# ScalarE asks for the next function's table at four places where it waits, in a kernel of two attentions and eight experts

## The chip, the cores and the metric

The kernel runs on one core of a Trainium2 chip. The metric is the device time of one execution in microseconds (us). Five engines take part: TensorE (PE in the profile; PEld is its weight load), VectorE (DVE), ScalarE (ACT), GpSimd (POOL) and SyncE (SP), which here only issues transfers.

## The reference, cut to what matters

Three blocks follow each other on `x` of 2 x 256 rows of 256. Of each, the functions that ScalarE computes are what the change touches.

```python
x = x + _L0_xattn_ref(_layernorm(x), ctx_512, ctx_512, ...)   # 16 heads, 4096 keys
x = x + _L0_attn_ref(_layernorm(x), ...)                      # masked, with feature sums
x = x + _L0_ffn_ref(_layernorm(x), ...)                       # attention, then experts
...
def _layernorm(x, axis=-1, eps=1e-05):
    return (x - m) / jnp.sqrt(v + eps)
...
# in _L0_attn_ref, behind its heads
QK_lse = logsumexp(l_scores, axis=-1, keepdims=True)
g_log_norm = jnp.log(jnp.clip(global_out_cumsum[..., None] - gqk_sum, 1e-24)) + global_scale
log_norm = jnp.logaddexp(QK_lse, g_log_norm)
g_prime_scale = jnp.exp(global_scale - log_norm)
...
# in _L0_ffn_ref
src = _rmsnorm(x + _gqa(x, ...), norm1_w)      # x * rsqrt(mean(x * x) + 1e-06)
probs = jax.nn.sigmoid(src @ gate_w)           # picks 2 of 8 experts for each row
h = jax.nn.gelu(jnp.einsum('ecd,edf->ecf', padded_x, w1), approximate=False)
return _rmsnorm(src + moe, norm2_w)
```

## The kernel before

The order of every engine is written out by hand: each engine has a list of instructions and counting semaphores between them. The rows are kept as four tiles of 128 rows, which the code calls R; a half `r` is two of them.

The program is a row of blocks. At the end of a block all engines meet at a barrier, and none starts the next before the last has come. The blocks are: the first attention (lines 411 to 875, some 457 us), the masked attention (`attention(True)`, with `lead_act` as ScalarE's part ahead of its loop), a short block that combines the two sums of the masked attention and projects them (line 1716), the attention of the last block (`attention(False)`), and the experts (line 1880).

ScalarE evaluates a function out of a table that it holds for one set of functions at a time. The compiler puts an instruction `ACT_TABLE_LOAD` ahead of an activation whose function is not in the table that is held. Copy, Identity and Square get no load of their own anywhere in this program. The kernel already has two small activations that are there for their table alone: line 602 (Exp, in the first attention) and line 1046 (Exp, in `lead_act`). Each takes one column of `ve` and writes one column of `rec`.

The names that the steps of the prediction touch:

- `lead_act`: `rows_T_act(act, 1, 0)` and `(1, 1)` copy the turned attention output from PSUM into `lnT` (line 935). TensorE waits for each with `s_rowsT_read` before it projects two row tiles (`project_pe`, line 941), and between the projections it turns the eight tiles of the next weights (`weights_T_pe`, line 1102). ScalarE copies these out (line 1042). Ahead of the fifth copy stands `ln_act(act, 1, 0)`, the square root of the row variances (line 922), for which VectorE waits with `s_std` (line 915) before it norms the rows (line 917) that TensorE turns next (line 928) for the query, key and value product (line 1108).
- The end of the masked loop: at i = 8 ScalarE does `exps(7, 1)` (line 1524, the last Exp), at i = 9 `outputs(7)` (line 1515, four copies). In the next block it waits for `c_ln1`, which VectorE raises behind line 1722, does two Ln (lines 1765 and 1766), waits for `c_ln1` again (raised behind line 1731) and does three Exp (lines 1768 to 1770).
- The experts' start: two square roots of `ln_act(act, 3, r)`, and behind the second the gate's four Sigmoid (line 2067), for which VectorE waits at line 1954.
- The end: behind the last `high_part` (line 2082) ScalarE waits for `m_sum` (VectorE's sums, line 2035), squares two row tiles (line 2096), and takes the square root of their means (`ln_act(act, 4, 0)`, line 922), and then the same for the second half. VectorE waits for each root (line 1877), scales the rows, adds them to `X`, and SP stores the half (line 1890).

Of the kernel before, what the change touches and what calls it, by code (L numbers as in the profile page):

```python
# [12 lines left out]
ACT = mybir.ActivationFunctionType  # L13
# [9 lines left out]
NG = B * H // GH  # L23
# [78 lines left out]
def build(nc, t_in, out):  # L102
# [4 lines left out]
    with ExitStack() as ctx:  # L107
# [24 lines left out]
        onesf = sb("onesf", [P, P])  # L132
# [5 lines left out]
        ve = sb("ve", [P, RT])  # L138
# [33 lines left out]
        rec = sb("rec", [P, 2, GH])  # L172
# [747 lines left out]
        def ln_act(act, n, r):  # L920
            act.wait_ge(s_var, 2 * n + r)
            act.activation(sd[:, RH[r]], ve[:, RH[r]], ACT.Sqrt).then_inc(s_std, 1)  # L922
# [9 lines left out]
        def rows_T_act(act, n, r):  # L932

            act.wait_ge(s_rowsT, 2 * n + r + 1)
            act.activation(lnT[:, :, 2 * P * r:2 * P * r + 2 * P], LB[r].rearrange("p (k n) -> p k n", k=KT),  # L935
                           ACT.Copy).then_inc(s_rowsT_read, 1)
# [73 lines left out]
        def half_squares(b, side, q):  # L1010
            return ps[:, LOG_BANKS[b][side][q], H * M:H * M + H]
# [15 lines left out]
        def logs_out_act(act, b, side):  # L1027

            for q in range(2):
                act.wait_ge(s_logs, 4 * b + 2 * side + q + 1)  # L1030
                act.activation((fk if side == 0 else fq)[b][:, q, :, 0:M], log_bank(b, side, q), ACT.Copy)
                act.activation(halfsq[side][:, 2 * b + q, :], half_squares(b, side, q), ACT.Copy).then_inc(s_logs_read, 1)

        def lead_act(act, copy_T):
            rows_T_act(act, 1, 0)
            rows_T_act(act, 1, 1)
            for w in range(8):
                if w == 4:
                    ln_act(act, 1, 0)
                act.wait_ge(s_wT, w + 1)  # L1040
                o = wqkvT[:, :, P * w:P * w + P] if w < 6 else woT2[:, :, P * (w - 6):P * (w - 6) + P]
                act.activation(o, WB[w % 2][:, 0:2 * P].rearrange("p (k n) -> p k n", k=KT),
                               ACT.Copy).then_inc(s_wT_read, 1)
            rows_T_act(act, 2, 0)
            ln_act(act, 1, 1)
            act.activation(rec[:, 0, 0:1], ve[:, 0:1], ACT.Exp)
            high_act(act, 0, False, 1)
            rows_T_act(act, 2, 1)
            high_act(act, 1, False, 2)
            for side in range(2):  # L1050
                rows_out_act(act, 0, side)
            logs_out_act(act, 0, 0)
            copy_T(act, "K", 0)
            features_exp(act, 0, 1)
            high_act(act, 2, False, 3)
            features_exp(act, 0, 0)
            high_act(act, 3, False, 4)
            for side in range(2):
                rows_out_act(act, 1, side)
            copy_T(act, "Q", 1)  # L1060
            copy_T(act, "K", 1)
            for side in range(2):
                logs_out_act(act, 1, side)
# [84 lines left out]
        def attention(masked):  # L1148
# [75 lines left out]
            with nc.Block() as block:  # L1224
                if masked:
                    @block.gpsimd
                    def _(pool):
                        lead_pool(pool)
# [289 lines left out]
                @block.scalar  # L1518
                def _(act):
                    def exps(g, k):  # L1520
                        act.wait_ge(*after("a_st", 2 * g + k + 1))
                        if g >= 1:
                            act.wait_ge(*after("a_pv", 2 * g - 1 + k))
                        act.activation(PTn[:, k, :], ps[:, 4:6, :], ACT.Exp, scale=SCALE).then_inc(ts["a_exp"], 1)  # L1524

                    def features_high(g):

                        n = use_no["F", g]
                        act.wait_ge(*after("a_t", n + 1))
                        act.activation(FH.rearrange("p a n -> p (a n)"), bank(n), ACT.Identity,  # L1530
                                       bias=small_eps).then_inc(ts["a_fh"], 1)

                    if masked:
                        lead_act(act, copy_T)
                        for i in range(1, NG + 2):
                            g, o = i - 1, i - 2
                            has_g = 0 <= g < NG
                            if has_g:
                                features_high(g)
                                copy_T(act, "QT", g)  # L1540
                                exps(g, 0)
                            if i + 1 < NG:
                                copy_T(act, "Q", i + 1)
                            if o >= 0:
                                outputs(act, o)
                            if has_g:
                                exps(g, 1)
                            if i + 1 < NG:
                                copy_T(act, "K", i + 1)
                            if i in (2, 3):  # L1550
                                features_exp(act, 1, F_SIDES[i - 2])
                    else:
                        copy_T(act, "Q", 0)
                        copy_T(act, "K", 0)
                        for i in range(NG + 2):
                            g, o = i - 1, i - 2
                            has_g = 0 <= g < NG
                            if has_g:
                                exps(g, 0)
                            if o >= 0:  # L1560
                                sums_out(act, o)
                            if i + 1 < NG:
                                copy_T(act, "Q", i + 1)
                                copy_T(act, "K", i + 1)
                            if has_g:
                                exps(g, 1)
# [313 lines left out]
        with nc.Block() as block:  # L1880
# [166 lines left out]
            @block.scalar  # L2047
            def _(act):
                rows_T_act(act, 5, 0)
                rows_T_act(act, 5, 1)  # L2050

                def squares(R):
                    act.wait_ge(s7["m_h_rows"], R + 1)
                    act.activation(acc[:, R, :], lnx[:, R, :], ACT.Square, accum_out=ss[:, R:R + 1]).then_inc(s7["m_squares"], 1)  # L2054

                squares(0)
                squares(1)
                ln_act(act, 3, 0)
                rows_T_act(act, 6, 0)
                rows_T_act(act, 6, 1)  # L2060
                squares(2)
                squares(3)
                ln_act(act, 3, 1)
                for R in range(RT):
                    act.wait_ge(s7["m_lg"], R // 2 + 1)
                    act.wait_ge(s7["m_rs"], R // 2 + 1)
                    act.activation(pr[:, R, :], LG_[R], ACT.Sigmoid, scale=rs[:, R:R + 1]).then_inc(s7["m_sg"], 1)
                act.wait_ge(s7["m_rankT"], 1)
                act.activation(rankT[0:E, :], RT_, ACT.Copy).then_inc(s7["m_rankT_read"], 1)
                for b, (lo, hi) in enumerate(BATCH):  # L2070
                    act.wait_ge(s7["m_gathered"], b + 1)
                    for k in range(KT):
                        act.activation(sT[:, lo:hi, k, :], GB_[b][k][:, 0:(hi - lo) * CAP].rearrange("p (e n) -> p e n", n=CAP),
                                       ACT.Copy).then_inc(s7["m_slots"], 1)

                def high_part(n):
                    t = AFTER[n]
                    act.wait_ge(s7["m_y"], n + 1)
                    act.wait_ge(s7["m_ws"], LAST_OF[t] + 1)
                    if n >= 2:  # L2080
                        act.wait_ge(s7["m_out"], n - 1)
                    act.activation(yx[:, n % 2, 0, :], YB_[n % 2], ACT.Copy,
                                   scale=ws[:, t:t + 1]).then_inc(s7["m_y_high"], 1)

                for e in range(E + 1):
                    if e < E:
                        for u in range(2):
                            act.wait_ge(s7["m_h"], 2 * e + u + 1)
                            act.activation(hT[:, e, 2 * u:2 * u + 2, :], UP[u].rearrange("p (f n) -> p f n", f=2),
                                           ACT.Gelu).then_inc(s7["m_g"], 1)  # L2090
                    for n in DOWNS[e]:
                        high_part(n)
                for r in range(2):
                    for R in (2 * r, 2 * r + 1):
                        act.wait_ge(s7["m_sum"], r + 1)
                        act.activation(lnx[:, R, :], acc[:, R, :], ACT.Square,  # L2096
                                       accum_out=ss[:, R:R + 1]).then_inc(s7["m_sum_squares"], 1)
                    ln_act(act, 4, r)
# [165 lines left out]
```

## Time and profile before

| what | value |
| --- | --- |
| median of 3 runs | 761.75 us |
| lowest and highest of these | 758.65, 769.56 us |
| the profiled execution's own time | 761.92 us |
| its span, first to last instruction | 760.2 us |
| mean granted clock of TensorE, of full speed | 0.928 |
| busy share of the span | PE 91%, DVE 67%, ACT 59%, POOL 12% |
| table loads on ScalarE | 11 |

The busy shares are means over blocks that have different limits. In the first attention TensorE is busy nearly without a break; in the masked attention's last part, in the short block and at the experts' end it idles while VectorE and ScalarE hand small results to each other. What one table load is worth is therefore read where it stands, in the timeline of its own stretch, and not from ScalarE's 59%.

### The profile page before, as it was taken

What the parts mean: (1) busy time and instruction counts of PE and PEld (TensorE: products, weight loads), DVE (VectorE), ACT (ScalarE), POOL (GpSimd) and SP (SyncE); (2) the same over time, 40 slices, a digit from 0 to 9 for tenths busy, and PEclk for the clock granted to TensorE, in tenths of its full rate; (3) what the DMA queues carried; (4) which work ended last, traced back from release to release, by engine and by line L of the source; (5) the groups of instructions that cost most, each with busy time, mean ns of one, the idle gap of its engine ahead of it and who ended that gap; (6) DMA issues with size and microseconds to landing.
All of it is one profiled execution on the core that took longest, in us unless ns stands there. A gap on an engine that the chain in (4) does not pass through costs nothing. (4 is left out here: it accounts for less than half of the span.)

```text
span 760.2 us, 14905 instructions
## 1 busy us (share of the span) xinstructions
PE 688.4 (91%) x6006; PEld 432.4 (57%) x6006; DVE 507.9 (67%) x949; ACT 450.0 (59%) x656; POOL 93.0 (12%) x164
## 2 busy tenths in 40 slices
PE   5887999999999999999999898899996679769995
PEld 3553455555555555556555455676663545459883
DVE  5688698877788868787898104748663667661223
ACT  2522587777777877777777894534554236532222
POOL 1203310012110023100006200100000100020000
PEclk9987699999999999999999999959997869967998
DMA  8788045356326633664370000050000060000000
GB/s 288 149 126 144 9 60 67 52 75 84 42 44 85 84 43 43 85 84 56 43 135 2 2 2 1 0 206 32 1 2 1 0 221 2 14 3 1 1 1 28
DMA packets 23868, 44.04 MB, mean 58 GB/s; under 512 B 8824, under 2 KB 17272, under 8 KB 20916
## 3 DMA queue, kind: packets, MB, share of 16 engines
q1 hardware_dynamic: 22840, 42.30, 31.1%
q8 instruction: 48, 0.79, 0.4%
q10 hardware_dynamic: 960, 0.79, 0.4%
q14 instruction: 20, 0.16, 0.1%
HBM read 17.13 MB, written 0.52 MB: 23 GB/s over the span
## 5 line engine op out<-in xcount | busy, mean ns | idle before, releaser
L660 DVE TENSOR_REDUCE mx<-ps 128x1 f32<-128x512 f32 x448 | 282.5, 685 | 58.5 <-PE ps L772 57.8
L594 ACT ACTIVATE PT<-ps 128x1024 f32<-128x1024 f32 x256 | 259.7, 1024 | 60.6 <-PE ps L790 60.0
L806 PE MATMUL ps<-PT,Vg 128*32 128x256 f32 x2048 | 160.8, 392 | 0.9 <-issue 0.7
L772 PE MATMUL ps<-stack,QSx 48*128 48x512 f32 x512 | 137.7, 509 | 5.3 <-DVE mx L666 4.0
L790 PE MATMUL ps<-QTx,stack 50*128 50x256 f32 x1024 | 113.6, 288 | 4.8 <-ACT QTx L615 2.5
L790 PEld LDWEIGHTS ps<-QTx,stack 50*128 50x128 f32 x1024 | 104.3, 189 | 21.8 <-ACT PT L594 8.3
L772 PEld LDWEIGHTS ps<-stack,QSx 48*128 48x128 f32 x512 | 55.1, 189 | 105.0 <-DVE mx L660 56.8
L806 PEld LDWEIGHTS ps<-PT,Vg 128*32 128x32 f32 x2048 | 42.3, 108 | 36.7 <-ACT PT L594 2.2
L1524 ACT ACTIVATE PT<-ps 128x1024 f32<-128x1024 f32 x32 | 32.8, 1025 | 31.8 <-PE ps L1352 31.6
L1578 DVE TENSOR_REDUCE Qg<-ps 128x2 f32<-128x512 f32 x64 | 41.1, 683 | 13.8 <-PE ps L1328 13.3
L666 DVE TENSOR_REDUCE mx<-ps 128x2 f32<-128x1024 f32 x32 | 37.4, 1218 | 4.6 <-PE ps L772 4.5
L500 POOL CAST kpt<-kr 128x512 fp32r<-128x512 f32 x24 | 14.6, 608 | 194.1 <-ACT kr L611 194.1
L627 ACT ACTIVATE Vg<-ps 128x256 f32<-128x256 f32 x64 | 21.1, 382 | 26.8 <-PE ps L831 26.8
L831 PE MATMUL ps<-wv,ctxT 128*128 128x128 f32 x256 | 35.7, 293 | 0.9 <-ACT ctxT L606 0.9
L831 PEld LDWEIGHTS ps<-wv,ctxT 128*128 128x128 f32 x256 | 31.7, 200 | 8.2 <-DVE mx L660 4.9
L1266 PE MATMUL ps<-identf,big 128*128 128x128 f32 x176 | 30.7, 309 | 4.1 <-PEq L1716 3.6
L501 POOL TENSOR_TENSOR kpt<-kr,kpt 128x512 f32<-128x512 f32 x24 | 30.7, 1279 | 1.9
L1266 PEld LDWEIGHTS ps<-identf,big 128*128 128x128 f32 x176 | 21.9, 156 | 10.2 <-DVE big L976 3.8
L826 PE MATMUL ps<-ctxT,wk 128*128 128x512 f32 x48 | 27.4, 681 | 0.0
L682 DVE RECIPROCAL rec<-ps 128x8 f32<-128x8 f32 x8 | 1.6, 202 | 36.1 <-PE ps L838 36.1
L611 ACT ACTIVATE kr<-ps,bkc 128x512 f32<-128x512 f32 x24 | 16.5, 687 | 15.5 <-PE ps L826 15.5
L1384 PE MATMUL ps<-PT,V 128*32 128x256 f32 x256 | 23.5, 440 | 0.9 <-issue 0.7
(284 smaller groups left out, 819.2 us busy)
## 6 DMA issues: line engine op xcount, KB each, us to landing
stack<-kpt SPq DMA_DIRECT2D x180, 128.0 KB, 4.6
ctxn<-in_ctx_dram SPq DMA_DIRECT2D x8, 512.0 KB, 11.1
ctxT<-in_L_ffn_w_dram SPq DMA_DIRECT2D x8, 512.0 KB, 7.4
big<-in_L_ffn_w_dram SPq DMA_DIRECT2D x8, 512.0 KB, 7.5
stack<-kpt SPq DMA_DIRECT2D x20, 64.0 KB, 3.0
kpt<-in_L_attn_Wqkv_w_dram SPq DMA_DIRECT2D x1, 768.0 KB, 4.9
X<-in_x_dram SPq DMA_DIRECT2D x1, 512.0 KB, 4.4
out_dram<-X SPq DMA_DIRECT2D x2, 256.0 KB, 2.1
```

The costliest lines, as they stand in the source:

```text
L501: pool.tensor_tensor(kl[:, sl], kr[:, i % 2, :], kh[:, sl], ALU.subtract).then_inc(s_k_parts, 1)
L594: act.activation(PTs[s % 4], ST[s % 2], ACT.Exp, scale=SCALE).then_inc(s_probs, 1)
L660: dve.tensor_reduce(mx[:, g % 2, u % 8, u // 8:u // 8 + 1], max_bank(n), AX.X, ALU.max).then_inc(s_max_reduced, 1)
L666: dve.tensor_reduce(mx[:, 0, u % 8 - 1:u % 8 + 1, u // 8], ps[:, at:at + 2, :], AX.X, ALU.max).then_inc(s_max_reduced, 2)
L772: pe.matmul(max_bank(n), QSx[t, g % 2, r // 2, :], stack[t, g % 2, r // 4, 512 * c:512 * c + 512], start=True, stop=True).then_inc(s_max_s ...
L790: return pe.matmul(ST[s % 2][:, tile, 256 * jj:256 * jj + 256], stack[rows, g % 2, jj, P * t:P * t + P], QTx[rows, g % 2, 2 * jj:2 * jj + ...
L806: mm = pe.matmul(ACC[32 * j:32 * j + 32, 0:L], Vg[:, g % 2, v0:v0 + 32], PTs[s % 4][:, L * j:L * j + L], start=(t == 0), stop=(t == SPG - 1))
L826: mm = pe.matmul(o, wk[:, P * half:P * half + P], ctxT[:, b, at:at + 512], start=True, stop=True)
L831: mm = pe.matmul(o[:, P * q:P * q + P], ctxT[:, b, P * t:P * t + P], wv[:, P * half:P * half + P], start=True, stop=True)
L1266: mm = pe.transpose(o[:, L * p + P * q:L * p + P * q + P], T[:, 2 * b + q, h:h + 2, :].rearrange("p h d -> p (h d)"), identf[:, :])
L1524: act.activation(PTn[:, k, :], ps[:, 4:6, :], ACT.Exp, scale=SCALE).then_inc(ts["a_exp"], 1)
L1578: dve.tensor_reduce(nmall[:, 2 * b + q, at:at + 3:2], bank_of(u), AX.X, ALU.max, negate=True).then_inc(ts["a_sr"], 1)
```

## The change

A helper `load_table` runs one activation of a given function on one column of `onesf` (ones) into one column of `rec`. It is called at four new places, and takes the place of the activation at line 1046. None of them has a wait of its own.

```diff
+        def load_table(act, function):
+
+            act.activation(rec[:, 0, 0:1], onesf[:, 0:1], function)
+
         def lead_act(act, copy_T):
+            load_table(act, ACT.Sqrt)
             rows_T_act(act, 1, 0)
             rows_T_act(act, 1, 1)
...
             ln_act(act, 1, 1)
-            act.activation(rec[:, 0, 0:1], ve[:, 0:1], ACT.Exp)
+            load_table(act, ACT.Exp)
...
                             if has_g:
                                 exps(g, 1)
+                            if i == NG:
+                                load_table(act, ACT.Ln)
                             if i + 1 < NG:
                                 copy_T(act, "K", i + 1)
...
                 ln_act(act, 3, 1)
+                load_table(act, ACT.Sigmoid)
                 for R in range(RT):
...
                     for n in DOWNS[e]:
                         high_part(n)
+                load_table(act, ACT.Sqrt)
                 for r in range(2):
```

No other engine's instructions change. ScalarE has 11 table loads before and 11 after; with the four new one-column activations its program is longer by four instructions. The changed kernel's lines are numbered some 5 to 9 higher behind each edit.

The first place is the start of the masked attention on ScalarE; the rows run from the branch into the block to the second square root. Before:

```order
L1518 UNCONDITIONAL_BRANCH
L935 ACTIVATE lnT<-ps 128x2x256 x2
L1042 ACTIVATE ctxT<-ps 128x2x128 x4
L922 ACT_TABLE_LOAD
L922 ACTIVATE sd<-ve 128x2
L1042 ACTIVATE ctxT<-ps 128x2x128 x2
L1042 ACTIVATE PT<-ps 128x2x128 x2
```

And now:

```order
L1523 UNCONDITIONAL_BRANCH
L1036 ACT_TABLE_LOAD
L1036 ACTIVATE rec<-onesf 128x1
L935 ACTIVATE lnT<-ps 128x2x256 x2
L1047 ACTIVATE ctxT<-ps 128x2x128 x4
L922 ACTIVATE sd<-ve 128x2
L1047 ACTIVATE ctxT<-ps 128x2x128 x2
```

The load has moved up over two copies of turned rows and four of turned weights; it now stands behind the branch that ends the barrier, ahead of the first copy.

The second place is ScalarE at the end of the masked attention and the start of the short block: the last Exp, the four output copies, the branches, and the two Ln. Before:

```order
L1524 ACTIVATE PT<-ps 128x1024
L1515 ACTIVATE kpt<-ps 128x68 x4
L1224 UNCONDITIONAL_BRANCH
L1762 UNCONDITIONAL_BRANCH
L1765 ACT_TABLE_LOAD
L1765 ACTIVATE Qg<-kpt 128x64
L1766 ACTIVATE Qg<-Qg 128x64
L1768 ACT_TABLE_LOAD
```

And now:

```order
L1529 ACTIVATE PT<-ps 128x1024
L1036 ACT_TABLE_LOAD
L1036 ACTIVATE rec<-onesf 128x1
L1520 ACTIVATE kpt<-ps 128x68 x4
L1229 UNCONDITIONAL_BRANCH
L1769 UNCONDITIONAL_BRANCH
L1772 ACTIVATE Qg<-kpt 128x64
L1773 ACTIVATE Qg<-Qg 128x64
L1775 ACT_TABLE_LOAD
```

The Ln load has moved over the barrier, ahead of the four copies. The Exp load behind the two Ln stays where it was.

The last place is ScalarE's end, from the last three `high_part` on. Before:

```order
L2082 ACTIVATE yx<-ps,Vg 128x256 x3
L2096 ACTIVATE lnx,Qg<-PT 128x256 x2
L922 ACT_TABLE_LOAD
L922 ACTIVATE sd<-ve 128x2
L2096 ACTIVATE lnx,Qg<-PT 128x256 x2
L922 ACTIVATE sd<-ve 128x2
```

And now:

```order
L2090 ACTIVATE yx<-ps,Vg 128x256 x3
L1036 ACT_TABLE_LOAD
L1036 ACTIVATE rec<-onesf 128x1
L2105 ACTIVATE lnx,Qg<-PT 128x256 x2
L922 ACTIVATE sd<-ve 128x2
L2105 ACTIVATE lnx,Qg<-PT 128x256 x2
```

The load has moved up over the two squares, to the place where ScalarE waits for VectorE's sums. At the fourth place, ahead of the Sigmoid, the load stands between the same two activations as before (the second square root and the first Sigmoid), and one one-column activation has been added behind it.

## Rows read from the trace of the kernel before

**Rows 1.** Groups by line on ACT: count | busy us, mean ns | idle before.
```profile
L922 ACT ACT_TABLE_LOAD x4 | 5.1, 1283 | 0.1
```

**Rows 2.** Timeline of ACT, short block: start us, us, what, [idle before <-releaser].
```profile
595.73 1.28 ACT L922 ACT_TABLE_LOAD   x1
599.36 0.20 ACT L922 ACTIVATE sd<-ve 128x2 f32<-128x2 f32 x1 [2.35 <-DVE ve L913]
```

**Rows 3.** Timeline of ACT, start of the masked attention.
```profile
459.55 1.08 ACT L935 ACTIVATE lnT<-ps 128x512 f32<-128x512 f32 x2 [2.65 <-PE ps L928]
...
464.49 0.66 ACT L1042 ACTIVATE ctxT<-ps 128x256 f32<-128x256 f32 x2 [0.88 <-PE ps L1102]
465.16 1.28 ACT L922 ACT_TABLE_LOAD   x1
466.46 0.20 ACT L922 ACTIVATE sd<-ve 128x2 f32<-128x2 f32 x1
466.57 0.64 ACT L1042 ACTIVATE ctxT<-ps 128x256 f32<-128x256 f32 x2
```

**Rows 4.** Timeline of PE and DVE in the same stretch.
```profile
458.91 0.06 DVE L1627 MEMSET Qg<- 128x1 f32 x1 [0.90 <-PEq L411]
...
460.29 2.04 PE L941 MATMUL ps<-wo,lnT 128*128 128x256 f32 x4 [0.34 <-ACT lnT L935]
...
465.79 0.17 DVE L913 TENSOR_SCALAR ve<-mv 128x2 f32<-128x2 f32 x1
465.81 1.03 PE L941 MATMUL ps<-wo,lnT 128*128 128x256 f32 x4
...
466.99 0.71 PE L1102 MATMUL ps<-identf,kpt 128*128 128x128 f32 x4
...
467.69 0.66 PE L928 MATMUL ps<-identf,lnx 128*128 128x128 f32 x4
...
469.03 5.43 PE L1108 MATMUL ps<-ctxT,lnT 128*128 128x512 f32 x16 [0.69 <-ACT lnT L935]
```

**Rows 5.** Busy time by window; the third number from the end is the granted clock.
```profile
459.00:460.00 1.00, 0.95 (x8) 0.71 (x7) 0.00 (x0) 0.45 (x1) 0.00 (x0) 1.00 0.03 8
460.00:463.00 3.00, 2.71 (x9) 2.26 (x10) 0.42 (x1) 0.84 (x3) 0.00 (x0) 0.50 0.00 0
463.00:464.00 1.00, 1.00 (x5) 0.85 (x5) 0.00 (x0) 0.56 (x2) 0.00 (x0) 0.79 0.00 0
```

**Rows 6.** Timeline of ACT and DVE, end of the masked attention and short block.
```profile
578.98 1.02 ACT L1524 ACTIVATE PT<-ps 128x1024 f32<-128x1024 f32 x1 [1.22 <-PE ps L1352]
...
583.96 0.58 ACT L1515 ACTIVATE kpt<-ps 128x68 f32<-128x68 f32 x4 [3.96 <-PE ps L1298]
584.82 1.28 ACT L1765 ACT_TABLE_LOAD   x1 [0.27 <-PEq L1224]
...
585.11 0.43 DVE L1722 TENSOR_TENSOR Qg<-Qg 128x16 f32<-128x16 f32 x4
586.12 0.31 ACT L1765 ACTIVATE Qg<-kpt 128x64 f32<-128x64 f32 x1
...
586.60 0.23 DVE L1726 SCALAR_TENSOR_TENSOR Qg<-Qg 128x64 f32<-128x64 f32 x1 [1.06 <-ACT Qg L1766]
...
587.78 0.22 DVE L1731 TENSOR_TENSOR Qg<-Qg 128x64 f32<-128x64 f32 x1
588.09 0.26 ACT L1768 ACTIVATE Qg<-Qg 128x64 f32<-128x64 f32 x1 [0.22 <-DVEq L1732]
...
592.64 1.11 PE L928 MATMUL ps<-identf,att 128*128 128x128 f32 x4 [8.71 <-DVE att L1746]
```

**Rows 7.** Timeline of ACT and DVE, start of the experts.
```profile
673.43 1.28 ACT L2067 ACT_TABLE_LOAD   x1
...
674.73 0.74 ACT L2067 ACTIVATE Qg<-ps,rs 128x8 f32<-128x8 f32 x4
675.50 0.18 DVE L1954 TENSOR_REDUCE Qg<-Qg 128x4 f32<-128x32 f32 x1 [0.37 <-ACT Qg L2067]
```

**Rows 8.** Timeline of ACT and DVE, end of the kernel.
```profile
748.64 0.47 ACT L2082 ACTIVATE yx<-ps,Vg 128x256 fp32r<-128x256 f32 x1 [2.63 <-PE ps L2213]
...
751.20 0.42 ACT L2096 ACTIVATE lnx<-PT 128x256 f32<-128x256 f32 x1 [2.08 <-DVE PT L2035]
...
752.12 1.28 ACT L922 ACT_TABLE_LOAD   x1
752.21 0.17 DVE L1875 TENSOR_SCALAR ve<-Qg 128x2 f32<-128x2 f32 x1 [0.45 <-ACT lnx L2096]
753.42 0.20 ACT L922 ACTIVATE sd<-ve 128x2 f32<-128x2 f32 x1
...
753.65 0.17 DVE L1877 RECIPROCAL rs<-sd 128x2 f32<-128x2 f32 x1 [1.27 <-ACT sd L922]
```

## The prediction

> **What bounds the kernel now.** I read the groups by line first: 11 loads of one length, 1283 ns [rows 1], 14.1 us in all. So the most that any placing of four of them can give is 4 x 1.30 = 5.2 us, 0.7% of the span. The question is which of the four are on the way to the end, and for how much. For that I read the timeline of each stretch, ScalarE beside the engine that waits for it.
>
> One thing has to be seen before the sum. A load has no wait of its own; the wait hangs on the activation behind it. In the short block a load runs from 595.73 to 597.01, and the square root behind it starts only at 599.36, when VectorE's variances are there [rows 2]. A load thus already runs inside the wait of its own activation, if ScalarE comes there early. It costs time only where ScalarE comes late, and moving it is worth only what it overhangs.
>
> **Place 1, the start of the masked attention.** The load runs from 465.16 to 466.44, the root starts at 466.46, and VectorE's variances were ready at 465.79 + 0.17 = 465.96 [rows 3, 4]. With a step of 0.02 the root could have started at 465.98, so the load overhangs by 466.46 - 465.98 = 0.48 us. That is what goes.
>
> What comes: the load now stands at the head of the block. VectorE starts there at 458.91, behind the barrier [rows 4]; I take the same instant for ScalarE. Its first copy of turned rows started at 459.55 [rows 3], so only 0.64 us of the 2.65 us of idle time ahead of that copy lies in this block; the rest is ahead of the barrier, where the load can't go. Load 458.91 to 460.19, one column at 460.21. A 0.20 us activation lets the next start 0.11 us after its own start (466.46 to 466.57 [rows 3]), so the copy starts at 460.32 in place of 459.55: 0.77 us late. TensorE waits for exactly this copy (460.29, 0.34 us idle before it [rows 4]) and is then busy with projections and turned weights until the fourth projection ends at 465.81 + 1.03 = 466.84. It idles 0.15 us for the fifth weight copy, held up by load and root, and goes on at 466.99 [rows 4]. After the change TensorE reaches that point at 467.61, and the root, at 465.98 + 0.77 = 466.75, with the weight copy 0.11 us behind it, is no longer late. So the shift there is 0.77 - 0.15 = 0.62 us. The normed rows, too, are late by only 0.29 us (466.75 against 466.46) while TensorE is late by 0.62, so TensorE sets the pace, through the turned rows at 467.69 into 5.43 us of products without a break [rows 4]. What is queued behind the load on ScalarE is thus just what TensorE needs first: **+0.6 us**.
>
> The clock bears on this. In this stretch the granted clock falls to 0.50 (the 1.2 GHz level) from 460 to 463 and is back at full (2.4 GHz) within 463 to 464 [rows 5], after the pauses between the blocks. The same four matmuls of a projection take 2.04 us at the low level and 1.03 us at the high one [rows 4]. If rise and fall stay at their instants while the work comes 0.77 us later, about half of that is paid back: +0.62 - 0.38 = +0.24. If they move along with the work it is +0.62. I take +0.6, since the clock after a longer pause has no row here, and keep +0.2 as the lower end.
>
> **Place 2, the end of the masked attention.** The last Exp ends at 580.00 and the output copies start at 583.96, after 3.96 us of idle time [rows 6]. Load and column (1.30 + 0.20 = 1.50 us) fit with 2.4 us to spare, so the new place costs nothing; without that cover it would be 1.4 us. What goes: the load from 584.82 to 586.10. VectorE's line 1722 ends at 585.11 + 0.43 = 585.54; from VectorE's line 1731 (ends 588.00) to the Exp that waits for it (588.09) a semaphore step takes 0.09 us [rows 6]. So Ln can start at 585.63 in place of 586.12: 0.49 us. The other 0.8 us of the load were hidden behind VectorE's own line 1720 and 1722. The Exp load behind the two Ln stays, and starts 0.49 us earlier; VectorE's chain from line 1726 waits for the second Ln and moves as well; so does the first Exp. Behind it VectorE works on alone until TensorE starts at 592.64 [rows 6]. **-0.5 us**; if the clock, low in the products behind it, rises at the same instant as before, half of it, -0.25.
>
> **Place 3, the Sigmoid.** The load starts at 673.43, behind the square root, and the Sigmoid right behind the load at 674.73 [rows 7]. The changed kernel has the load between the same two instructions, so nothing is won. The added column puts 0.11 us ahead of the first Sigmoid (0.20 at most), and VectorE waits for the Sigmoids (0.37 us idle at 675.50 [rows 7]): **+0.1 us**. The 11 us of waiting that ScalarE has later lie behind the Sigmoids and are of no use to them.
>
> **Place 4, the end.** The last `high_part` ends at 749.11, the first square starts at 751.20 after 2.08 us of idle time: 1.50 us fit. The old load runs from 752.12 to 753.40, and the root at 753.42 is waited for by VectorE (1.27 us idle [rows 8]). But VectorE's mean is ready at 752.21 + 0.17 = 752.38, so the root can start at 752.40 or so, 1.02 us earlier, with 1.28 us of load taken away. From there to the last store everything is a chain of small steps on ScalarE and VectorE: **-1.0 us**.
>
> **Sum.** +0.6 - 0.5 + 0.1 - 1.0 = -0.8 us on the profiled execution's own 761.92, which gives 761.1. That execution is 0.17 us above the median of the runs shown (761.75), which makes 761.0 on the median. The ends from the clock: +0.2 - 0.5 + 0.1 - 1.0 = -1.2 (760.6) and +0.6 - 0.25 + 0.2 - 1.0 = -0.45 (761.3).
>
> A rule speaks against taking 1.30 us for a load. The Trainium skill, ScalarE: Activation LUTs, section What ACT_TABLE_LOAD costs, gives 1283 ns for the load and some 1380 ns more for a drain, 2.66 us for every switch. The trace agrees on the first number and shows no second: the load at 465.16 begins as the copy ends (464.49 + 0.66 = 465.15), and the root follows it by 0.02 us [rows 3]. By the Trainium skill's figure place 1 would cost about 2 us, and place 4, where the 2.08 us would no longer cover it, would give 0.3 instead of 1.0: about +1.3 us in sum.
>
> **The rivals.**
> - *Slower, by the clock at place 1.* The late load lengthens TensorE's pause ahead of the first projection from 0.34 to 1.11 us, and the low clock lasts that much longer and more. For it: the low stretch begins where the pauses are [rows 5]. Against it: there are 0.95 us of work in the microsecond ahead, and the added pause is short. A microsecond at the low level does half the work of one at the high level, 0.5 us lost. A low stretch longer by its own 3.3 us costs 1.7, in sum +0.9: 762.7. It decides once the stretch is longer by 1.6 us. Chance 0.2.
> - *All four loads had been on the path* and all four waits hide them: -5.2 us, 756.6. The rows of places 1 to 3 speak against it, each by an engine that comes at its own time. Chance 0.05.
> - *It does nothing*: the loads do move, but the gain at the end is met by the delay at the head (place 1 at 1.4 us, if ScalarE leaves the barrier 0.8 us after VectorE). 761.75. Chance 0.15.
> - *A switch costs more than its load* (a drain that the rows don't tell, about 1.4 us more where a load has other work ahead of it). At place 1 the first copy would be 2.1 us late and place 4 would give 0.3: 763.1. Chance 0.03. This is what the Trainium skill's figure (ScalarE: Activation LUTs, above) comes to.
> - The forecast: 0.57.
>
> **How the numbers follow.** All cases lie between 756.6 and 763.1, within 0.7% of the median, far inside the 2% (15 us) that I take for about what a measurement of this kernel can tell from no change. The same kernel ran in 758.65, 761.75 and 769.56, so what lies in one median is mostly the kernel's own spread. Range 757.0 to 765.5: down to the case of full gain, up past the slow case by the 2 to 3 us by which a median of a few such runs may lie off. Two per cent either way needs a mechanism that none of the cases has; only the spread is left: faster 0.01, slower 0.02, same 0.97.
>
> **What would show it.** Place 1: the first copy into `lnT` starts about 1.4 us behind VectorE's memset in place of 0.64, the root has no load ahead of it, and the products of line 1108 start 0.6 us later counted from that memset. Place 2: a load at once behind the last Exp, the Ln about 0.7 us behind VectorE's first instruction of its block. Place 3: the first Sigmoid 1.4 us behind the load's start. Place 4: the root about 0.3 us behind the squares in place of 1.3, and the last store 1.0 us sooner after the sums. Wrong would be a first copy that is not late (ScalarE came to the block earlier), a root at the end that waits for something else for a microsecond, or a low clock stretch of another length in the first blocks, which would move the total by more than all four places.

## The result, and the profile after

The changed kernel takes 755.4 us (median of 14 runs, 750.98 to 758.71) against 761.88 us (14 runs of the kernel before beside it, 756.31 to 769.56). The ratio is 0.9907, with a 95% interval of 0.9880 to 0.9935: 6 to 7 us faster, less than 2%, but clear. That is more than the 5.2 us that four loads could give in all. 755.4 lies below the range 757.0 to 765.5. Here and below a ratio compares fast runs alone (those within 1.5% of the fastest run of their own kernel), and it is not the quotient of the two medians, which can lie up to 0.003 away.

The profiled execution took 753.54 us, its span is 751.7 us, and the mean granted clock is 0.942 (0.928 before). ScalarE does what the change says. The start of the masked attention, place 1, in the timeline of the changed kernel (the third row is VectorE's first instruction of the block, a memset, which serves below as the block's start; the rows of before are [rows 3, 4]):

```profile
458.46 1.28 ACT L1036 ACT_TABLE_LOAD   x1 [1.96 <-PEq L411]
458.50 1.07 PE L928 MATMUL ps<-identf,att 128*128 128x128 f32 x8 [1.51 <-PEq L411]
458.53 0.06 DVE L1634 MEMSET Qg<- 128x1 f32 x1 [0.90 <-PEq L411]
459.76 0.20 ACT L1036 ACTIVATE rec<-onesf 128x1 f32<-128x1 f32 x1
459.87 1.06 ACT L935 ACTIVATE lnT<-ps 128x512 f32<-128x512 f32 x2
460.59 2.05 PE L941 MATMUL ps<-wo,lnT 128*128 128x256 f32 x4 [1.02 <-ACT lnT L935]
...
466.96 0.20 ACT L922 ACTIVATE sd<-ve 128x2 f32<-128x2 f32 x1 [0.49 <-DVE ve L913]
...
469.96 0.70 PE L1113 MATMUL ps<-ctxT,lnT 128*128 128x512 f32 x1 [0.69 <-ACT lnT L935]
```

The load begins as the barrier opens, and the first copy into `lnT` comes 1.34 us behind VectorE's memset, in place of 0.64. TensorE's wait for it grew from 0.34 to 1.02 us.

ScalarE at the other three places (the timeline of the changed kernel; before: [rows 6 to 8]):

```profile
572.26 1.02 ACT L1529 ACTIVATE PT<-ps 128x1024 f32<-128x1024 f32 x1 [1.23 <-PE ps L1357]
573.30 1.28 ACT L1036 ACT_TABLE_LOAD   x1
574.60 0.20 ACT L1036 ACTIVATE rec<-onesf 128x1 f32<-128x1 f32 x1
575.88 0.58 ACT L1520 ACTIVATE kpt<-ps 128x68 f32<-128x68 f32 x4 [1.08 <-PE ps L1303]
577.54 0.31 ACT L1772 ACTIVATE Qg<-kpt 128x64 f32<-128x64 f32 x1 [1.08 <-DVEq L1731]
...
665.77 1.28 ACT L1036 ACT_TABLE_LOAD   x1
667.07 0.20 ACT L1036 ACTIVATE rec<-onesf 128x1 f32<-128x1 f32 x1
667.18 0.72 ACT L2075 ACTIVATE Qg<-ps,rs 128x8 f32<-128x8 f32 x4
...
741.19 0.47 ACT L2090 ACTIVATE yx<-ps,Vg 128x256 fp32r<-128x256 f32 x1 [2.63 <-PE ps L2222]
741.68 1.28 ACT L1036 ACT_TABLE_LOAD   x1
742.98 0.20 ACT L1036 ACTIVATE rec<-onesf 128x1 f32<-128x1 f32 x1
743.75 0.42 ACT L2105 ACTIVATE lnx<-PT 128x256 f32<-128x256 f32 x1 [0.56 <-DVE PT L2042]
...
744.96 0.20 ACT L922 ACTIVATE sd<-ve 128x2 f32<-128x2 f32 x1 [0.31 <-DVE ve L1882]
```

This is near what the steps had: the Ln starts 1.66 us behind the output copies in place of 2.16 (577.54 - 575.88 against 586.12 - 583.96), the first Sigmoid 1.41 us behind its load in place of 1.30, and the root at the end 1.21 us behind the first square in place of 2.22.

So where do the 8.5 us between the two spans (760.2 and 751.7) come from? The same events in both traces cut the span into pieces:

| stretch | before, us | after, us | difference |
| --- | --- | --- | --- |
| start to VectorE's memset (first attention) | 458.91 | 458.53 | -0.38 |
| to the first query, key and value product | 10.12 | 11.43 | +1.31 |
| to the start of the last masked Exp | 109.95 | 102.30 | **-7.65** |
| to the first Ln | 7.14 | 5.28 | -1.86 |
| to the last load ahead of the experts' root | 83.43 | 84.24 | +0.81 |
| to the first Sigmoid | 5.18 | 5.40 | +0.22 |
| to the last `high_part` | 73.91 | 74.01 | +0.10 |
| to the end of the span | 11.56 | 10.51 | -1.05 |

The gain sits in the 110 us of the masked attention, in which no instruction of any engine has changed but for the input of one one-column Exp. The windows show what has. The kernel before (the columns are those of [rows 5]: the window, its length, then busy time and, in brackets, count of instructions of TensorE, its weight loads, VectorE, ScalarE and GpSimd, then the granted clock, the DMA share and GB/s):

```profile
491.00:494.00 3.00, 1.01 (x9) 0.81 (x7) 2.93 (x7) 3.00 (x7) 1.73 (x2) 1.00 0.00 0
494.00:508.00 14.00, 13.25 (x55) 10.60 (x54) 5.00 (x7) 4.56 (x13) 1.19 (x1) 0.51 0.39 134
```

And the changed kernel:

```profile
463.00:466.00 3.00, 3.00 (x12) 2.54 (x11) 0.83 (x3) 1.11 (x3) 0.00 (x0) 0.50 0.00 0
466.00:467.00 1.00, 1.00 (x6) 0.79 (x5) 0.86 (x5) 0.47 (x3) 0.00 (x0) 0.85 0.00 0
492.00:494.00 2.00, 0.26 (x3) 0.03 (x1) 1.93 (x7) 2.00 (x6) 0.80 (x2) 1.00 0.00 0
494.00:508.00 14.00, 12.16 (x101) 9.61 (x105) 9.69 (x19) 8.50 (x19) 2.13 (x1) 1.00 0.54 195
```

Before, TensorE's clock is at its low level (1.2 GHz) from 494 to 508, and TensorE does 55 matmuls there; after, it stays at the high one (2.4 GHz) and does 101. Ahead of both lies the same pause of TensorE, 2 us long, in which it waits for ScalarE's squares of the turned queries and keys: 491.3 to 493.3 before, 492.3 to 494.3 after. At the head the low stretch is 3.4 us long before and 6.8 us after (it lasts into the window 466 to 467).

How much of the -7.65 us is this one stretch shows where ScalarE starts the first Exp of the masked attention, behind it. The timelines of the kernel before, of the changed one, and of a kernel of the experiments in which TensorE's pause is filled:

```profile
508.25 1.02 ACT L1524 ACTIVATE PT<-ps 128x1024 f32<-128x1024 f32 x1 [2.44 <-PE ps L1352]
503.27 1.02 ACT L1529 ACTIVATE PT<-ps 128x1024 f32<-128x1024 f32 x1 [1.14 <-PE ps L1357]
502.09 1.02 ACT L1527 ACTIVATE PT<-ps 128x1024 f32<-128x1024 f32 x1 [1.13 <-PE ps L1352]
```

From the first product to this Exp it is 39.22 us before (508.25 - 469.03) and 33.31 after (503.27 - 469.96): -5.91. The other 1.7 us fall where the kernel before has two further low stretches of 3.4 us that the changed kernel lacks, from 511.2 (0.3 us) and from 569.2 (1.5 us). Of the -1.86 us up to the first Ln, 0.5 are place 2. The rest goes with one more such stretch, from 579.5 to 582.9: the output copies start 4.98 us behind the last Exp's start before, and 3.62 after.

### The profile page after: what moved, and what is told of

The parts are those of the page before. It is cut to its first block and busy times, and to the rows that moved or that the text cites. A ratio compares the mean times of both kernels' runs of the same rounds, so it can differ in the third digit from the quotient of the medians.

```text
span 751.7 us, 14909 instructions
## 1 busy us (share of the span) xinstructions
PE 679.6 (90%) x6006; PEld 427.8 (57%) x6006; DVE 507.8 (68%) x949; ACT 450.5 (60%) x660; POOL 93.0 (12%) x164
## 5 line engine op out<-in xcount | busy, mean ns | idle before, releaser
L501 POOL TENSOR_TENSOR kpt<-kr,kpt 128x512 f32<-128x512 f32 x24 | 30.7, 1278 | 1.9
L1610 DVE TENSOR_TENSOR kpt<-ps,kr 128x384 f32<-128x384 f32 x32 | 16.9, 553 | 9.1 <-PE ps L1371 9.1
```

Source lines behind the costliest of these rows:

```text
L501: pool.tensor_tensor(kl[:, sl], kr[:, i % 2, :], kh[:, sl], ALU.subtract).then_inc(s_k_parts, 1)
```

## The experiments

Two questions had to be told apart: which of the four places brings the gain, and whether the clock's stretch behind the pause at 491 is the reason or an accident of two profiles. Every kernel was run beside the kernel before on the same chip; ratios are to it, with 95% intervals.

**Place 1 alone.** Only this line of the change (with the helper, through which the old one-column Exp of line 1046 now goes too):

```diff
         def lead_act(act, copy_T):
+            load_table(act, ACT.Sqrt)
             rows_T_act(act, 1, 0)
```

> Place 1 alone (the Sqrt load at the head of the masked attention), on the kernel before. Theory A, the later head changes where TensorE's low clock stretches fall behind it: most of the 6.5 us, ratio about 0.993, and the trace shows no low stretch between 490 and 510 us. Theory B, each place gives what its own rows say and the clock in the two profiles differed by chance: +0.6 to +1.3 us, ratio 1.001 or 1.002. Theory C, the gain comes from elsewhere (places 2 and 4 with what follows them): as B.

Measured: 756.63 us against 760.8, ratio 0.9940 (0.9904 to 0.9975). Place 1, the one for which the rows asked 0.6 us more, gains about 4 us alone. Its twelve runs lie in two groups, eight from 752.6 to 756.8 and four from 760.6 to 765.6; of the 35 runs of the kernel before beside it only one is under 757. The profile happens to be of the slowest of the twelve, and in it the clock does fall at 501, for 10 us; its block also starts 5.6 us later than in the profile of the kernel before (464.48 against 458.91), behind a first attention in which nothing was changed. The gain is theory A's; that the low stretch is gone, which theory A expected too, this trace does not show, and the faster runs have no trace.

**Place 2 alone.**

```diff
                                 exps(g, 1)
+                            if i == NG:
+                                load_table(act, ACT.Ln)
```

> Place 2 alone (the Ln load behind the last Exp of the masked attention). Theory A: -0.5 us, ratio 0.999 to 1.000. Theory C, the shorter pause between the masked attention and the short block keeps the clock up in the products behind it: -2 to -5 us, ratio 0.994 to 0.997. The Ln starts 0.5 us sooner behind the output copies in either.

Measured: 760.15 us, ratio 0.9990 (0.9965 to 1.0016). The interval holds the -0.5 us of theory A and excludes most of theory C. In its trace the Ln starts 1.67 us behind the output copies, 0.49 sooner than before.

**Place 4 alone.**

```diff
                     for n in DOWNS[e]:
                         high_part(n)
+                load_table(act, ACT.Sqrt)
```

> Place 4 alone (the last Sqrt load, in the wait for the sums). TensorE does nothing behind it, so its clock can't matter: -1.0 us by every theory, ratio 0.9987. A value of 0.995 or less would mean that the comparison itself has an offset that is no part of the mechanism.

Measured: 760.25 us, ratio 0.9997 (0.9971 to 1.0023). The whole is too small to be told from nothing; the trace has it:

```profile
747.24 0.47 ACT L2086 ACTIVATE yx<-ps,Vg 128x256 fp32r<-128x256 f32 x1 [2.63 <-PE ps L2218]
747.74 1.28 ACT L1036 ACT_TABLE_LOAD   x1
...
753.17 0.20 ACT L922 ACTIVATE sd<-ve 128x2 f32<-128x2 f32 x1 [1.16 <-DVE ve L1879]
```

From the last `high_part` to the second root it is 5.93 us, in place of 6.93 before (755.57 - 748.64): -1.00.

**The changed kernel without place 1.**

```diff
         def lead_act(act, copy_T):
-            load_table(act, ACT.Sqrt)
             rows_T_act(act, 1, 0)
```

> The changed kernel without place 1: places 2, 3 and 4. Theory A: -0.5 + 0.1 - 1.0 = -1.4 us, ratio 0.998. Theory B and C: as fast as the changed kernel or faster, ratio 0.990 to 0.993, since only the delay at the head is missing.

Measured: 760.13 us, ratio 0.9977 (0.9944 to 1.0009), where theory A has 0.998. The medians differ by 0.7 us. Without place 1 most of the gain is gone, and the low stretch from 494 to 508 is back (the window of this kernel):

```profile
494.00:508.00 14.00, 13.25 (x56) 10.60 (x54) 5.07 (x7) 4.90 (x14) 1.55 (x1) 0.52 0.35 122
```

The traces of place 2 and place 4 alone have it too (clock 0.55 and 0.51 in this window).

**A delay at the head that is no table load.** To the kernel before, with its loads where they were:

```diff
         def lead_act(act, copy_T):
+            act.activation(ptw[:, 0:1400], ptw[:, 0:1400], ACT.Copy)
             rows_T_act(act, 1, 0)
```

> The kernel before with one more copy on ScalarE at the head of the masked attention, 1400 columns of scratch onto themselves (1.35 us), and no table load moved. Theory A, the delay of TensorE's first projection is itself what changes the clock behind it: the first copy into lnT is 0.7 us late, the stretch of low clock from 494 to 508 is gone, -3 to -5 us, ratio 0.994 to 0.996, though the program only has more to do. Theory D, the table load's absence ahead of the root is what matters: +0.7 to +1.5 us, ratio 1.001 to 1.002.

Measured: 759.26 us against 760.27, ratio 0.9967 (0.9936 to 0.9999). The interval barely leaves 1 out, and the medians alone make it 0.9987, with runs of 764.0 and 764.6 among the twelve: a gain in the typical run is not shown. But the twelve reach down to 752.3 and 754.2, while the lowest of the 99 runs of the kernel before, over all the comparisons, is 755.85. The profiled one is the 752.3, 750.5 us of span, and it has no low stretch between 465 and 570, though there is more work on ScalarE and no load has moved:

```profile
456.73 1.37 ACT L1035 ACTIVATE PT<-PT 128x1400 f32<-128x1400 f32 x1 [1.98 <-PEq L411]
458.00 1.06 ACT L935 ACTIVATE lnT<-ps 128x512 f32<-128x512 f32 x2
```

```profile
488.00:512.00 24.00, 19.90 (x175) 14.26 (x173) 19.49 (x43) 12.21 (x25) 3.32 (x3) 1.00 0.51 186
```

So a delay that is no table load can take the low stretch away. How often it does was not traced; the gain is less than the 3 to 5 us expected, if there is one in the typical run.

**A longer delay at the head.** The same copy with 2900 columns.

> As head_copy with 2900 columns (2.60 us), which makes the first copy into lnT 1.9 us late. Theory A with a dependence on the instant: another delay gives another total; if only the length of the first low stretch counted (longer is enough), it would gain 2 to 4 us, ratio 0.995 to 0.997. Theory D: +1.9 to +2.7 us, ratio 1.0025 to 1.0035.

Measured: 762.59 us, ratio 1.0011 (0.9993 to 1.0029); all twelve runs lie at 760.2 or above. Its head stretch is 6.8 us long as in the changed kernel, and yet the clock falls again, at 500.6, for 10.2 us. A longer low stretch at the head is not what saves the time.

**The same delay 9 us later.**

```diff
+            act.activation(ptw[:, 0:1400], ptw[:, 0:1400], ACT.Copy)
             rows_T_act(act, 2, 0)
             ln_act(act, 1, 1)
```

> The kernel before with the same 1400-column copy 9 us later, ahead of the copy of the normed rows, where TensorE waits for it at full clock. It shifts all that follows by 1.2 us and leaves the head alone. If it is the shift of the later work against the clock's own instants that counts: no low stretch at 494, -3 to -5 us. If it is what the clock does at the head (its first low stretch, 3.4 us long before and 6.8 us after the change): low stretch at 495 as before, +1.2 us, ratio 1.0015.

Measured: 761.14 us, ratio 0.9982 (0.9951 to 1.0014). The interval reaches into the one expectation (0.994 to 0.996) and ends just beside the other (1.0015), so the time alone does not decide. Its twelve runs spread from 753.4 to 765.0; one lies below all 99 of the kernel before, and has no trace. The trace, of a run of 757.9, has the low stretch (491.7 to 505.3) as before.

**TensorE's pause filled.** To the kernel before, on TensorE alone:

```diff
+                        pe.wait_ge(s_v_read, 4)
+                        for n in range(14):
+                            pe.transpose(ps[:, 4, 0:P], identf[:, :], identf[:, :])
                         logs_pe(pe, 1, 0)
```

> The kernel before with 14 transposes of the identity on TensorE in its pause at 491.3 to 493.3 us, into a bank that the next products overwrite. If this pause is what brings the clock down at 494: no low stretch there, -5 to -7 us, ratio 0.991 to 0.994, without any change on ScalarE. If the low stretch has another cause: 0 to +0.3 us, ratio 1.000.

Measured: 754.18 us (753.16 to 755.17), ratio 0.9913 (0.9891 to 0.9935). The transposes run where the pause was, and the clock stays up behind them (timeline of TensorE, then the window):

```profile
490.92 1.69 PE L1429 MATMUL ps<-identf 128*128 128x128 f32 x14
493.07 0.56 PE L1137 MATMUL ps<-ctxT,PT 128*128 128x192 f32 x2 [0.46 <-ACT Vg L1025]
```

```profile
494.00:508.00 14.00, 12.43 (x121) 9.49 (x123) 9.66 (x22) 7.33 (x16) 0.95 (x1) 1.00 0.66 245
```

All six runs lie below every run of the kernel before, and none of the five kernels in which the pause is filled has a low stretch between 467 and 560 in its trace. This pause is the cause of the low stretch at 494. The 6 us are as much as the change gives, without any edit on ScalarE.

The same can be read without the spread between runs, by counting from the block's start (VectorE's memset) in each trace:

| kernel | block starts at | to the first Exp, us | to the last masked Exp, us |
| --- | --- | --- | --- |
| before | 458.9 | 49.3 | 120.1 |
| delay 9 us later | 455.9 | 50.4 | 120.7 |
| 2900-column copy | 461.9 | 50.4 | 119.4 |
| place 1 alone | 464.5 | 48.5 | 117.5 |
| 1400-column copy | 456.8 | 45.0 | 114.1 |
| changed kernel | 458.5 | 44.7 | 113.7 |
| pause filled | 458.7 | 43.4 | 112.3 |
| place 1, pause filled | 459.0 | 44.8 | 113.8 |
| all four places, pause filled | 456.3 | 43.6 | 113.9 |

The low stretch costs 6.0 us (49.3 against 43.4 with the pause filled), and further ones up to the last Exp 1.8 more. The block's own start lies anywhere from 455.9 to 464.5, behind a first attention that is the same in all of them: that is where much of the spread between runs comes from, and a single profile's total can't be read without it.

What goes with the fall can be read from the nine traces that still have the pause, one of each kernel, by the distance from the clock's rise at the head:

| kernel | clock rises at | pause, from that rise on | clock falls, from the rise on | low for |
| --- | --- | --- | --- | --- |
| before | 463.4 | 27.9 to 29.9 | 30.7 | 13.7 |
| delay 9 us later | 460.9 | 28.4 to 30.4 | 30.7 | 13.7 |
| place 1 alone (its slowest run) | 470.7 | 26.9 to 28.9 | 30.7 | 10.2 |
| 2900-column copy | 469.9 | 27.1 to 29.0 | 30.7 | 10.2 |
| 1400-column copy | 464.7 | 26.1 to 28.1 | no fall | 0 |
| changed kernel | 466.3 | 26.0 to 27.9 | no fall | 0 |

(The other three, without place 1, place 2 alone and place 4 alone, are as before: fall at 30.7, low for about 13.7.) Where the clock falls it does so at the same distance from its rise, wherever the pause lies. In these nine, a pause that ends by 28.1 us after the rise is not followed by a fall, and one that ends at 28.9 or later is. A delay at the head can move the pause against the clock: in the changed kernel the rise comes 2.9 us later and the pause 0.9. What sets the instant of the rise itself is open: the trace of all four places with the pause filled has the load at the head, too, and its clock is low there for 3.4 us only, not 6.8.

**With the pause filled, what is place 1 worth?** Place 1 and the 14 transposes, without places 2 to 4:

> Place 1 with TensorE's pause filled (14 transposes as in fill_pause). Theory E, place 1 gained only by where it put this pause against the clock's instants: with the pause filled nothing of that is left and the delay at the head shows, fill_pause's 754.2 plus 0.6 to 1.5, that is 754.8 to 755.7 us, ratio 0.992 to 0.9935. Rival F, the later head gains by something else as well: the two gains add, about 750 us, ratio 0.986 to 0.988.

Measured: 755.57 us (752.93 to 759.31), ratio 0.9925 (0.9896 to 0.9955). With the pause filled place 1 no longer adds a gain: 1.4 us above the filled kernel's 754.18 (measured on another chip, so by medians only). The traces give the same 1.4 us at the first Exp (44.8 against 43.4), as theory E has it; rival F's 750 is outside.

**Places 2 and 4 with the pause filled**, and **all four with the pause filled**:

> Places 2 and 4 with the pause filled, without places 1 and 3. Theory E: fill_pause's 754.2 less 0.5 and 1.0, 752.7 us, ratio 0.989 to 0.9905. Rival F: slower than all_fill by some us.

> The changed kernel with the pause filled. Theory E: 754.2 + 0.6 to 1.5 (place 1) - 0.5 + 0.1 - 1.0 = 753.4 to 754.3 us, ratio 0.9905 to 0.992: slower than two_four_fill by about 1 us and hardly faster than the changed kernel (755.4), whose slower runs should be gone. Rival F: about 749 us, ratio 0.984 to 0.986.

Measured: 753.88 us, ratio 0.9887 (0.9843 to 0.9931), and 753.7 us, ratio 0.9920 (0.9888 to 0.9952). Rival F's order, all four places the faster by some us, is not seen, and its 749 us is outside. The 1 us between the two by theory E can't be seen either: the medians agree, and the intervals overlap. One expectation is missed: the slower runs should have gone, and one of the twelve with all four places took 761.54 us, longer than any of the changed kernel. Two of the six runs of the first lie at 747.9 and 748.7, five microseconds under the others, with a granted clock of 0.949 against 0.938 to 0.940. In the trace of the 748.7 the low stretch at the start of the third attention is 13.7 us long (602.8 to 616.5), with the pause alone filled 20.5 (603.1 to 623.5): further clock stretches come and go.

**More pauses filled.** Places 2 and 4, the 14 transposes, and on TensorE:

```diff
+                for n in range(46):
+                    pe.transpose(ps[:, 4, 0:P], identf[:, :], identf[:, :])
                 for r in range(2):
                     pe.wait_ge(s_heads_out, r + 1)
...
                     mm.then_inc(s5["c_v"], 1)
+                for n in range(20):
+                    pe.transpose(ps[:, 4, 0:P], identf[:, :], identf[:, :])
...
+                for n in range(28):
+                    pe.transpose(ps[:, 4, 0:P], identf[:, :], identf[:, :])
                 pe.wait_ge(s7["m_M"], 1)
```

> two_four_fill with three more of TensorE's pauses filled by transposes of the identity: 46 ahead of the short block's first product, 20 at its end, 28 ahead of the ranks in the experts. Theory E (a pause brings the clock down behind it): the low stretches from 586 to 597, 613 to 631 and 675 to 686 us shrink or go; of their 37 us at half speed TensorE sets the pace in about half, so -5 to -10 us more, 743 to 748 us, ratio 0.976 to 0.983. If a pause is not what brings these down, or a transpose of the identity doesn't count as work: as two_four_fill.

Measured: 747.22 us (744.46 to 754.37) against 760.65, ratio 0.9820 (0.9778 to 0.9862): faster than both kernels, and 8 us faster than the changed one by the medians, as expected (743 to 748). The windows of the short block, the start of the third attention and the experts' start, of this kernel:

```profile
584.00:597.00 13.00, 9.25 (x50) 7.55 (x51) 8.41 (x27) 4.66 (x10) 1.14 (x1) 1.00 0.00 1
602.00:624.00 22.00, 18.92 (x112) 12.33 (x112) 12.47 (x28) 9.32 (x15) 0.29 (x1) 0.61 0.61 191
672.00:686.00 14.00, 14.00 (x121) 12.93 (x119) 6.06 (x19) 2.52 (x5) 0.00 (x0) 0.89 0.01 1
```

And of the kernel before:

```profile
584.00:597.00 13.00, 4.14 (x15) 3.34 (x15) 7.67 (x22) 6.58 (x14) 0.00 (x0) 0.61 0.00 0
611.00:633.00 22.00, 18.50 (x110) 12.19 (x110) 12.49 (x27) 9.34 (x15) 0.66 (x1) 0.61 0.60 191
674.00:688.00 14.00, 8.60 (x58) 7.35 (x59) 10.22 (x33) 2.94 (x8) 1.01 (x1) 0.63 0.00 1
```

The first and the third stretch are up (1.00 and 0.89 in place of 0.61 and 0.63). The second is not: its 20 transposes ended at 601.5, and TensorE still paused until 603.0, across the barrier. What each of the three fills gives by itself was not measured.

## Why the prediction was right or wrong

The direction was right and the size wrong: 0.8 us forecast, 6.5 measured. Point by point:

- *What goes and comes at place 1* was right in its own block. The first copy came 0.70 us later (0.77 forecast), the root waited for VectorE and not for a load. The product came 1.31 us later and not 0.62, while the head's low stretch lasted 3.4 us longer. The rival of a longer low clock had just this stretch (3.3 us) and priced it at 1.7 us; it cost 0.7. The barrier, too, was read rightly: ScalarE started 0.07 us ahead of VectorE.
- *Place 2, place 3, place 4*: -0.49, +0.11 and -1.00 us, against -0.5, +0.1 and -1.0. The load's length of 1.28 us with 0.02 behind it holds at the new places (741.68 to 742.96, then 742.98). The drain that the Trainium skill adds (ScalarE: Activation LUTs, section What ACT_TABLE_LOAD costs) shows at none of these places, so that rival is gone.
- *The rival that all four loads had been on the path* (-5.2 us) gives a time near the measured one and is still wrong: place 3 gained nothing, places 2 and 4 only what they overhang, and place 1 lost 1.3 us at the head of its block.
- *The step that failed* is the one on the clock at place 1. It priced the delay by what the clock does between 460 and 464 alone, took +0.2 and +0.6 as the ends, and let the rest of the program shift unchanged. But 28 us later lies a pause of TensorE that brings the clock down for 13.7 us or not. With the pause filled the low stretch is gone and place 1 gains nothing more. In the traces, what goes with it is the pause's distance from the clock's rise, and in the changed kernel the rise came 2.9 us later, the pause 0.9. The term that was missing is -5.9 us for this stretch in the two profiles (-7.65 with the shorter ones behind it); place 1 alone, its cost at the head included, gave 4 us in the medians. The rival on the clock had only the sign that costs. The last part did say that a low stretch of another length in the first blocks would move the total by more than all four places; it gave that no chance and no price, though the window from 494 to 508 could have been read beforehand. The range's lower end, made of the loads alone, was too high for that reason (at 757.0 it even leaves out the 756.6 of the full gain, down to which it was meant to go). That the change got faster by this, and not slower, is no merit of the forecast's: which way the shift would turn the clock no step of it had worked out.
- *What stays open*: why the changed kernel's gain (0.9907) is larger than that of a copy in the place of the load (0.9967, and less by the medians). Part is places 2 and 4 and the load that the copy leaves where it was, together some 2 us; the rest may be how often the clock falls in each, which single profiles can't count. Open is also what sets the length of the low stretch at the head.

## What to carry to other kernels

A load that the compiler placed already runs inside its own activation's wait; moving it up gives only what it overhangs, and at the head of a block, behind a barrier, it delays whatever the engine has to do first. To find where two traces part, cut both at events that they share, before explaining the difference by the instructions that were edited. Before pricing a shift of less than a microsecond, read the granted clock over the whole program, and look for pauses of TensorE with a long low stretch behind them: each can be a term of several microseconds that a small shift switches on or off. Such a pause is better filled with idle transposes into a bank that is overwritten anyway than moved by luck: one pause of 2 us filled gave 6 us, and four gave 13 together with the two loads that do pay, though one of the four kept its low stretch.

## What the runs showed of the hardware that was not expected

- A pause of 2.0 us on TensorE, with the engine busy on both sides, can be followed by 13.7 us at the low clock in which TensorE is busy for 13.25 of 14 us. The same pause 2 us nearer to the clock's last rise was followed by none. Filled with 14 transposes of the identity, it was followed by none either.
- In all seven traces with that fall it came 30.7 us behind the rise at the head, while the pause itself moved by 1.5 us.
- A copy that delays ScalarE's first work by some 0.7 us at the head of the block brought two of twelve runs (752.3 and 754.2 us) below all 99 of the kernel before, and the low stretch was missing in the one traced; a copy twice as long brought none, and its trace had the stretch.
